# Linear attention's heads computed token by feature in a vision tower on one Trainium2 core

### What is the reference?

```python
k_prime = softmax_kernel(k, proj_mat)          # exp(proj - max + eps)
q_prime = softmax_kernel(q, proj_mat)
kv = jnp.einsum('bhnf,bhnv->bhfv', k_prime, v)
out = jnp.einsum('bhnf,bhfv->bhnv', q_prime, kv)
k_sum = jnp.sum(k_prime, axis=2)
normalizer = jnp.einsum('bhnf,bhf->bhn', q_prime, k_sum)[..., None]
out = out / (normalizer + 1e-06)
out = jnp.transpose(out, (0, 2, 1, 3)).reshape(B, N, D)
return out @ W_proj.T + b_proj
```

### What does the change do?

The product of query features `qp` and key-value matrix `kvd` is written with the query features of 128 tokens as the stationary operand, for two halves of the tokens and eight pairs of heads. It lands in `heads_out` as token by feature. ScalarE's copy and the eight transposes of this layer are left out, and VectorE's normalisation waits for the product itself. Four `keep_busy` matmuls of the last image go with the transposes.

```diff
-            def heads_to_sbuf(b, L):
-                act.wait_ge(pv_done if L == 0 else o1_ps, b * 4 + 4 if L == 0 else b + 1)
+            def heads_to_sbuf(b):
+                act.wait_ge(pv_done, b * 4 + 4)
                 a.activation(outt[:], heads_out[:, :, :].rearrange("p a s -> p (a s)"),
-                             ACT.Copy).then_inc(outt_done[L], 1)
+                             ACT.Copy).then_inc(outt_done, 1)
...
-                if here[-2]:
-                    heads_to_sbuf(i - 2, 1)
...
-            def turn_heads(i, k, L):
-
-                if last_image(i + k) and L == 1:
-                    keep_busy(place("heads1"), 4)
-                heads.fill(pe, i, norm_done[L], 1, 1, -k)
-                pe.wait_ge(outt_done[L], i + k + 1)
+            def turn_heads(i, k):
+
+                heads.fill(pe, i, norm_done[0], 1, 1, -k)
+                pe.wait_ge(outt_done, i + k + 1)
...
             def linear_heads(i, k):
 
                 b = i + k
-                heads.fill(pe, i, outt_done[1], 1, 1, -k)
+                heads.fill(pe, i, norm_done[1], 1, 1, -k)
                 if last_image(b):
                     keep_busy(heads_out[:, 0, :], 4)
                 pe.wait_ge(qexp, b * 2 + 2)
                 pe.wait_ge(kv_done, b * 2 + 2)
-                for p in range(NH // 2):
-                    rows = slice(2 * VW * (p % 2), 2 * VW * (p % 2 + 1))
-                    last = mm(o_slots[rows, p // 2, :], kvd[:, p].rearrange("k a e -> k (a e)"), qp[:, p, :],
-                              start=True, stop=True)
-                last.then_inc(o1_ps, 1)
+                for t in range(T):
+                    for p in range(NH // 2):
+                        last = mm(heads_out[:, t, 2 * VW * p:2 * VW * (p + 1)], qp[:, p, t * P:(t + 1) * P],
+                                  kvd[:, p].rearrange("k a e -> k (a e)"), start=True, stop=True)
+                last.then_inc(outb_ps[1], 1)
...
-                if here[-2]:
-                    turn_heads(i, -2, 1)
```

More of the change, by code:

```diff
@@ L301, in per_image_layers @@
         pv_done = sem("pv_done")
-        outt_done = sems("outt_done", 2)
+        outt_done = sem("outt_done")
         outb_ps = sems("outb_ps", 2)
@@ L323, in per_image_layers @@
         kv_done = sem("kv_done")
-        o1_ps = sem("o1_ps")
         def neighbour_rows(engine):
@@ L973, in step @@
                 if here[-1]:
-                    heads_to_sbuf(i - 1, 0)
+                    heads_to_sbuf(i - 1)
                 if here[0]:
@@ L1134, in attend @@
                     pe.wait_ge(v_done[0], b + 1)
-                    heads.fill(pe, i, outt_done[0], 1, 1, -k)
+                    heads.fill(pe, i, outt_done, 1, 1, -k)
                 pe.wait_ge(exp_done, b * GROUPS + (2 * r + 2))
@@ L1170, in turn_heads @@
                                   ident[:])
-                last.then_inc(outb_ps[L], 1)
+                last.then_inc(outb_ps[0], 1)
             def features(i, k, qk, t):
@@ L1310, in step @@
                 if here[-1]:
-                    turn_heads(i, -1, 0)
+                    turn_heads(i, -1)
                 if here[0]:
```

### What did one profiled run look like?

How to read it: one execution, slowest core, us unless ns; L and a number is a source line. 1 busy time by engine, 2 the same in 40 slices (tenths; PEclk the granted TensorE clock), 3 DMA queues, 4 the chain that set the end, 5 groups by cost and what they waited for, 6 DMA issues and landing times. The chain is left out here.

```text
span 534.4 us, 10444 instructions
## 1 busy us (share of the span) xinstructions
PE 457.8 (86%) x4052; PEld 301.1 (56%) x4052; DVE 391.5 (73%) x729; ACT 246.7 (46%) x329; POOL 68.1 (13%) x119
## 2 busy tenths in 40 slices
PE   5858898789899899999989998998997879598875
PEld 2433355557577567757756775775764645243344
DVE  1342896846997898799699879959877274369977
ACT  1120174166357347545734744573373413238683
POOL 6000101010111102011110202011010010002300
PEclk9978789999999999999999999999999997989999
DMA  3689109144506715541670551224050050000004
GB/s 112 183 166 326 56 21 182 60 113 120 152 4 148 175 59 120 125 136 32 147 185 17 120 152 50 64 58 121 0 123 2 1 119 3 1 1 0 0 21 137
DMA packets 45091, 48.26 MB, mean 90 GB/s; under 512 B 5634, under 2 KB 38148, under 8 KB 45060
## 3 DMA queue, kind: packets, MB, share of 16 engines
q1 hardware_dynamic: 45006, 47.78, 35.3%
q10 hardware_dynamic: 54, 0.05, 0.0%
HBM read 18.03 MB, written 4.21 MB: 42 GB/s over the span
## 5 line engine op out<-in xcount | busy, mean ns | idle before, releaser
L700 DVE TENSOR_REDUCE negm<-score 128x4 f32<-128x1024 f32 x64 | 75.7, 1219 | 24.5 <-PE score L1126 23.5
L913 ACT ACTIVATE pt<-score 128x1024 f32<-128x1024 f32 x64 | 62.0, 1026 | 13.7 <-PE score L1157 13.1
L1081 PE MATMUL bank<-xt,wqkv 128*128 128x256 f32 x256 | 62.5, 394 | 1.6 <-ACT xt L884 1.6
L1081 PEld LDWEIGHTS bank<-xt,wqkv 128*128 128x128 f32 x256 | 47.9, 194 | 14.6 <-issue 7.7
L1126 PE MATMUL score<-ks,qs 96*128 96x256 bf16 x256 | 38.6, 284 | 13.7 <-DMA ks<-parts 6.3
L530 POOL TENSOR_TENSOR hb<-h,bproj 128x512 f32<-128x512 f32 x16 | 20.4, 1274 | 210.1 <-DVE h L744 133.1
L896 ACT ACTIVATE qkf<-bank,bqk 128x256 f32<-128x256 f32 x64 | 26.7, 468 | 29.7 <-PE bank L1081 29.7
L1157 PE MATMUL score<-qs,ks 99*128 99x256 bf16 x256 | 35.7, 276 | 5.1 <-DMA qs<-mt 3.0
L918 ACT ACTIVATE kp<-kp,small 128x1024 f32<-128x1024 f32 x16 | 18.4, 1150 | 44.2 <-DVE kp L715 44.2
L1126 PEld LDWEIGHTS score<-ks,qs 96*128 96x128 bf16 x256 | 22.1, 100 | 28.6 <-DMA ks<-parts 9.2
L1140 PE MATMUL heads_out<-pt,va 128*32 128x256 f32 x512 | 35.1, 393 | 0.0
(11 more groups left out here) (171 smaller groups left out, 859.9 us busy)
## 6 DMA issues: line engine op xcount, KB each, us to landing
qks<-parts SPq DMA_DIRECT2D x48, 256.0 KB, 4.3
xin<-in_x SPq DMA_DIRECT2D x8, 768.0 KB, 5.3
columns<-padded_gray SPq DMA_DIRECT2D x24, 256.0 KB
qs<-parts SPq DMA_DIRECT2D x48, 128.0 KB, 2.4
ks<-parts SPq DMA_DIRECT2D x48, 128.0 KB, 2.5
padded_gray<-gpad SPq DMA_DIRECT2D x8, 258.0 KB, 2.7
out_h<-hall SPq DMA_DIRECT2D x8, 256.0 KB, 2.1
wqkv<-in_L_attn_w_qkv SPq DMA_DIRECT2D x1, 768.0 KB, 6.8
```

The source lines that it names most:

```text
L700: v.tensor_reduce(negm[0][:, t, n:n + 4], score[g % 2][:, :, :].rearrange("p a (b s) -> p (a b) s", b=2), AX.X, ALU.max, negate=True).then ...
L913: a.activation(pt[:, g % 4].rearrange("p h t s -> p h (t s)"), score[g % 2][:, :, :], ACT.Exp).then_inc(exp_done, 1)
L1081: last = mm(dst[:, c * S:(c + 1) * S], wqkv[L][:, kc, col:col + P], xt[:, kc, :], start=(kc == 0), stop=(kc == KC - 1))
```

### How fast was the old version?

| | before |
|---|---|
| median of 3 runs | 536.26 us (534.58 to 537.28) |
| profiled execution | 536.2 us, span 534.4 us |
| TensorE matmul busy | 457.8 us, 86%, 4052 instructions |
| TensorE weight load busy | 301.1 us, 56%, 4052 instructions |
| VectorE busy | 391.5 us, 73%, 729 instructions |
| ScalarE busy | 246.7 us, 46%, 329 instructions |
| granted TensorE clock, mean | 0.968 of full speed |

### What was expected?

The prediction took TensorE, running in program order, as the limit where the change acts. From 536.3 us it added 11.0 for six middle steps and image 6 and subtracted 0.5 for image 7: 546.8 us, range 537 to 552.

### Did it help?

The edit cost 2.0% of the run time.

| | before | after |
|---|---|---|
| median | 536.77 us (534.58 to 537.90, 4 runs) | 548.16 us (546.03 to 554.71, 4 runs) |
| ratio | | 1.0204, 95% interval 1.0141 to 1.0267 |
| profiled execution | 536.2 us, span 534.4 | 546.03 us, span 544.2 |
| TensorE matmul busy | 457.8 us, 4052 instructions | 465.0 us, 4112 instructions |
| TensorE weight load busy | 301.1 us | 315.6 us |

The changed kernel is slower by 1.4 to 2.7%. ScalarE lost 7.6 us of work and TensorE gained 7.2. The medians are over all four runs; the ratio compares the means of the fast runs and so leaves out the longest run of after (554.71 us, at a mean granted clock of 0.951 where its others had 0.966 to 0.969).

What follows compares the result with a forecast made beforehand.

Steps and rivals of the forecast that it cites:

- The main cause, weight loads: Turned product on TensorE: 128-column float32 loads at an estimated 107 ns outlast 64 moving columns; 3.5 us, 1.6 more than before.
- The removed work in middle steps: Between max transpose and column scores: dropping eight transposes (0.88 us) only lengthens the wait for the rows' DMA; buys little.
- What the length costs a middle step: Longer product ahead of last row scores, maxima and max transpose delays them all: 1.6 us in each of six middle steps.
- The term that missed: image 6: The longer product at image 6 was charged about 1.4 us, beside the six middle steps.
- Last image: Image 7, where nothing overlaps: product to denominator goes from 4.26 us to about 3.7, a gain of 0.5.
- Rival for not slower: Loads hide or stream like short ones: product 2.1 us, about 535.7 us; chances 0.08 faster, 0.14 within 0.5%.

### Why was the prediction right, and where one of its terms was not?

The change turns the linear heads' product around (32 TensorE instructions with 128 stationary and 64 moving columns in place of 16 with 64 and 256), and takes out ScalarE's copy and eight transposes. I forecast 546.8 us, range 537 to 552; it came to 548.16 us, ratio 1.0204 (1.0141 to 1.0267). The kernel got slower because the turned product takes 3.52 us where the old one took 1.88, and 1.5 us of that are added to every middle step, while the removed work was worth nothing there. With the product alone turned the kernel took 552.45 us, with copy and transposes alone taken out 532.59, and with the turned product at half of its stationary columns 536.19, beside 536.42 for the kernel before.

**The main cause, weight loads.** The forecast took the new product at 3.5 us instead of 1.88, because a float32 load of 128 columns was estimated at 107 ns, more than its 64 moving columns need. The product takes 3.52 us, 110 ns an instruction. That the load sets this was tested: with half of the stationary columns the same 32 instructions took 2.01 us and a step 45.98 us; with twice the moving columns they took 3.57 us. So it is neither the number of instructions nor a sum of load and matmul. The estimate was said to come from the mean durations of three loads (110, 136 and 194 ns for 32, 64 and 128 columns) at 0.83 ns a column. Their slope is 0.81 ns a column up to 64 columns, 0.91 from there and 0.88 over all, which gives 104 to 116 ns for 128 columns: 107 lies inside, but the rows do not single it out. Their height includes a fixed part that overlaps, since loads that show 192 ns each follow one another every 110. The Trainium skill, "TensorE: Matmul & The Clock Gate", section "LDWEIGHTS (loading the stationary operand)", states a load time of the columns divided by 1.2, in ns, whatever the rows; by that rule 128 columns are an estimate of 107 ns, and the trace agrees with 110 ns between instructions. The same page of the Trainium skill, section "Weight-path perf modes — Fast Weight Load (FWL) and DoubleRow", has a faster load for full 128-column weights that are not float32. The trace agrees: the 128-column loads of the column scores in bfloat16 show 98 ns on average, 64-column ones in bfloat16 109, and the product's 128-column loads in float32 192 (those of the identity matrix for transposes, also float32, 141).

Moving columns do not explain the change: the old product had 256 in each of 16 instructions, the new one 64 in each of 32, half as many in all. The old one was short because its instructions followed each other every 118 ns, while the query and key product, with as many moving and 128 stationary columns, takes 220 an instruction. The old product's instructions write the two halves of the PSUM partitions in turn; that two of them run side by side would fit the 118 ns, but no run here shows it.

**The removed work in middle steps.** The forecast said that the transposes' 0.88 us would turn into a wait, because the column scores wait for a DMA that starts from the max transpose. With copy and transposes alone taken out a step took 45.91 us, against 45.90 before; with the product alone turned it took 47.40, against 47.41 in the changed kernel. From max transpose to column scores it is 3.49 to 3.51 us in all four kernels. In place of the removed 0.88 us TensorE waits 0.47 us for the copied maxima, whose PSUM bank the next product reuses, and 0.33 us (0.17 before) for the DMA; the rest lies in the tails of the instructions ahead of the waits, as of the max transpose, which shows 0.28 us and whose follower used to start 0.11 us behind it.

**What the length costs a middle step.** The forecast was 1.6 us in each of six steps, 9.6 us. The products of images 0 and 6 lie 278.93 us apart where they lay 269.66 apart: 9.27 us. The five steps from image 1 on make 7.54 of it, 1.51 each (223.44 and 230.98 us; with the product alone turned 230.94, with copy and transposes alone out 223.33). The first step makes 1.73 (46.22 and 47.95 us), and there the cause is less sure: at the same granted clock of 1.00 it took 47.76 us with the product alone turned, but also 46.88 with half of the stationary columns, where the product takes only 0.13 us more than the old one. Of the 1.64 us of length 1.51 count because the next thing on TensorE, the transpose of `xn`, had been ready for 0.38 us when the old product ended. I had not seen that the product also covers about 1.5 us of waiting for VectorE; it shows when the product is moved behind the max transpose. The kernel then takes 571.4 us in a single run: TensorE waits 1.57 us, its granted clock falls to 0.50 in five of six steps, and steps last 51.2 us. By these rows I estimate that shortening the old product would have bought at most 0.38 us a step. Whether the length would count less in another place stays open, since the clock fell in that run.

**The term that missed: image 6.** The forecast charged 1.4 us between the products of images 6 and 7. The trace has 33.39 us before and 33.41 after, 0.02 us. The chain that I charged did grow by 1.38 us (from image 6's product to the end of image 7's last VectorE split, 12.50 and 13.88 us), but two things took it back in these two profiled executions. The DMA of those splits released TensorE 6.32 us after the last split before and 5.38 after; in four other kernels it took 5.31 to 6.14 us, with no order that follows the change. And the stretch from there to image 7's product, with 25 filler matmuls, took 14.57 and 14.15 us, at granted clocks of 0.77 and 0.76; where the clock stayed at 1.00, with copy and transposes alone taken out, it took 13.80. The stretch before the change, after it, and with copy and transposes alone taken out (start and end, length, busy times of PE, PEld, DVE, ACT and POOL, granted clock, DMA):

```profile
438.00:452.70 14.70, 13.47 (x175) 7.58 (x175) 8.66 (x12) 5.18 (x6) 0.00 (x0) 0.77 0.01 3
```

```profile
448.80:463.00 14.20, 13.32 (x174) 7.71 (x174) 8.66 (x12) 5.17 (x6) 0.00 (x0) 0.76 0.01 3
```

```profile
438.50:452.50 14.00, 10.65 (x175) 6.11 (x175) 8.66 (x12) 5.17 (x6) 0.00 (x0) 1.00 0.02 4
```

So the size holds for the chain and not for the span, and a two-trace comparison can't say what this term is worth on average.

**Last image.** The forecast was 0.5 us gained from product to denominator; it is 0.44 (4.26 to 3.82), a gain of 2.26 us from copy and transposes (2.00 us with these alone taken out) less 1.82 for the turned product (2.00 to 3.82).

**The rest.** The spans differ by 9.80 us: 1.00 before the first product, which the forecast did not have, 9.27, 0.02, -0.44, and -0.05 behind the last denominator. The 1.00 us belongs to no changed instruction: the first product started between 147.6 and 153.6 us in the six kernels whose product stands in this place, without following the change. The profiled execution of after is its fastest run. The ratio of 1.0204 is about 10.9 us, its interval 7.6 to 14.3, which has room for 9.80 and for the forecast 10.5. That the sum came so close is partly luck: the 1.4 us charged for image 6 did not show, 1.0 us before the first product was not foreseen, and repeated runs of one kernel lie several us apart.

**Rival for not slower.** The strongest case for a kernel that is not slower asked for loads that stream as fast as the short ones, 2.1 us for the product and about 535.7 us. With 64 stationary columns this is just what happens, 2.01 us and 536.19 us; with 128 it is not.

### What carries over to other kernels?

Before turning a product around, count its weight loads and the columns of each beside the moving columns: in float32 on this chip 64 moving columns did not cover a 128-column load (110 ns an instruction), and 128 cost almost nothing more (112 ns). The turned product has half the moving columns of the old one and still takes 3.52 us in place of 1.88. Here work taken out from between a transfer's start and its use only lengthened the wait (a step of 45.91 us for 45.90), while 1.64 us added ahead of the transfer made the step 1.51 longer; so ask of each piece on which side it stands. And look for waits that a piece of work covers: taken away from its place, the 3.5 us product left a wait of 1.57 us behind which the granted clock fell, and the step grew by 3.8 us, from 47.4 to 51.2.

### What did the runs show of the hardware that was not expected?

- A wait of 1.57 us for VectorE, inside a TensorE that had been busy 8.39 of the 10 us before, was followed by a granted clock of 0.50; the next eight row scores took 1.91 us instead of 1.04. This is the kernel with the turned product behind the max transpose, in five of its six steps. In the step of image 0 the same wait of 1.57 us left the clock at 1.00.
- The clock fell in different places of nearly the same program: in 438.00 to 452.70 us before the change (0.77), in the same piece of work after it (0.76), nowhere there with copy and transposes alone removed (1.00), and one piece earlier (0.57) with the product alone turned, where a 3.5 us product took 5.52. Between the products of images 6 and 7 the last of these took 37.65 us where the changed kernel took 33.41, about 4 us more.
- Doubling the moving columns from 64 to 128 in a float32 stream of 128-column loads changed the spacing from 110 to 112 ns. With 128 stationary and 64 moving columns, 32 instructions show 3.68 us in float32 (128 rows) and 1.10 us in bfloat16 (96 rows).
